# Relative attention: where the norm of a row is computed, VectorE or GpSimd

**Profile.** The page is one execution under the profiler, slowest core; times in us unless marked ns, Lnnn a source line. Parts: engine busy times, 40 slices in busy tenths (PEclk is TensorE's granted clock), DMA queues, the critical chain, the costliest instruction groups (busy, mean ns, idle before and its releaser), DMA issues. The chain is left out here.

```text
span 1299.4 us, 39678 instructions
## 1 busy us (share of the span) xinstructions
PE 1054.9 (81%) x11975; PEld 696.2 (54%) x11991; DVE 954.1 (73%) x3661; ACT 801.9 (62%) x1649; POOL 536.6 (41%) x738
## 2 busy tenths in 40 slices
PE   3788888865888788886897788888887758999998
PEld 1455555542444444443784555656565545666665
DVE  3799999954777776775564589998899648777764
ACT  2599999963777777774232688778786422433331
POOL 6899999922222222220100465656666800000000
PEclk9899999995999999998898899999999769999999
DMA  7100000002000000000220599888888440000000
GB/s 202 42 3 1 0 0 0 2 5 59 5 2 0 0 0 0 0 1 14 61 59 20 157 236 236 232 233 232 228 236 224 120 130 1 17 10 9 8 9 17
DMA packets 171539, 91.30 MB, mean 70 GB/s; under 512 B 8954, under 2 KB 169604, under 8 KB 171188
## 3 DMA queue, kind: packets, MB, share of 16 engines
q1 hardware_dynamic: 170388, 89.67, 25.4%
q10 hardware_dynamic: 1056, 0.48, 0.1%
HBM read 52.11 MB, written 38.01 MB: 69 GB/s over the span
## 5 line engine op out<-in xcount | busy, mean ns | idle before, releaser
L832 POOL TENSOR_TENSOR rr<-ms_eps,minus_half 128x16 f32<-128x16 f32 x64 | 186.5, 2932 | 21.1 <-DVE ms_eps L1034 21.0
L559 PE MATMUL psum<-identb,stacks 128*128 128x128 bf16 x1800 | 138.4, 224 | 47.2 <-DVE stacks L1185 13.2
L1175 DVE TENSOR_REDUCE rowmax<-psum 128x4 f32<-128x768 f32 x128 | 123.0, 961 | 57.0 <-PE psum L2167 57.0
L559 PEld LDWEIGHTS psum<-identb,stacks 128*128 128x128 bf16 x1800 | 111.5, 100 | 80.4 <-issue 39.0
L1380 DVE CUSTOM_DVE_ANT_0 summed<-psum,pos_score 128x128 f32<-128x128 f32 x512 | 117.8, 285 | 22.6 <-PE psum L2369 17.7
L1969 ACT ACTIVATE pos_rows<-psum 128x512 f32<-128x512 f32 x72 | 43.0, 597 | 137.3 <-PE psum L2553 129.6
L384 POOL TENSOR_TENSOR rstd<-vareps,minus_half 128x4 f32 (+1 forms) x16 | 16.8, 1050 | 251.4 <-DVE vareps L375 227.6
L2411 PE MATMUL psum<-consts,summed 128*128 128x128 f32 x512 | 84.0, 288 | 44.8 <-DVE summed L1386 42.9
L1855 ACT ACTIVATE probsT<-psum 128x512 f32<-128x512 f32 x128 | 76.5, 598 | 59.4 <-PE psum L654 40.7
L891 POOL TENSOR_TENSOR rest<-staged,stacks 128x128 f32<-128x128 f32 x32 | 13.7, 427 | 206.9 <-ACT stacks L542 206.9
L1386 DVE TENSOR_TENSOR summed<-summed,topmost 128x512 f32<-128x512 f32 x128 | 96.5, 754 | 3.4
(11 more groups left out here) (320 smaller groups left out, 2823.1 us busy)
## 6 DMA issues: line engine op xcount, KB each, us to landing
skew<-pos_rows SPq DMA_DIRECT2D x128, 258.0 KB, 3.9
pos_score<-skew SPq DMA_DIRECT2D x128, 256.0 KB, 4.1
ctxT<-in_ctx_dram SPq DMA_DIRECT2D x1, 2048.0 KB, 8.3
yT<-in_ctx_dram SPq DMA_DIRECT2D x32, 64.0 KB, 1.9
ctxT<-in_ctx_dram SPq DMA_DIRECT2D x32, 64.0 KB, 1.8
out_dram<-X SPq DMA_DIRECT2D x8, 256.0 KB, 2.3
pos_rows<-in_ctx_dram SPq DMA_DIRECT2D x25, 64.0 KB, 2.0
w_up<-in_L_ffn_w_e_dram SPq DMA_DIRECT2D x2, 512.0 KB, 6.5
```

The lines of the kernel that those rows point to most:

```text
L559: last = pe.transpose(turned[:, t, :], stacks[:, which, 2 * t:2 * t + 2, :].rearrange("s h k -> s (h k)"), identb[:, :])
L832: pool.tensor_tensor(out=rr[:, par, i * H:(i + 1) * H], in0=ms_eps[:, i * H:(i + 1) * H], in1=minus_half[:, 0:H], op=ALU.pow).then_inc(A.r ...
L1175: dve.tensor_reduce(rowmax[:, par, PT * r:PT * r + PT].rearrange("s (h b) -> s b h", b=2), B.max_space, AX.X, ALU.max, negate=True).then_i ...
```

**Starting point.**

| | before |
|---|---|
| time, median of 3 | 1308.64 us (1308.15 to 1314.52) |
| profiled execution | 1301.14 us, its span 1299.4 us |
| TensorE busy | 1054.9 us (81%) |
| VectorE busy | 954.1 us (73%) |
| ScalarE busy | 801.9 us (62%) |
| GpSimd busy | 536.6 us (41%) |
| relative attention, the loop | from about 740 to 1010 us of the span |

**Task.**

```python
def _layernorm(x, axis=-1, eps=1e-05):
    m = jnp.mean(x, axis=axis, keepdims=True)
    v = jnp.var(x, axis=axis, keepdims=True)
    return (x - m) / jnp.sqrt(v + eps)
...
    x = x + _L1_attn_ref(_layernorm(x, axis=-1), L1_attn_Wq, L1_attn_bq, L1_attn_Wk, L1_attn_bk, L1_attn_Wv, L1_attn_bv, L1_attn_Wp, L1_attn_bp, L1_attn_Wo, L1_attn_bo, L1_attn_u, L1_attn_v)
    x = x + _L1_xattn_ref(_layernorm(x, axis=-1), itok_S_0_31, ctx_1024)
```

**Patch.** VectorE keeps `bn_stats` and `bn_aggr` (`row_stats`); mean and variance go to one of two buffers, `meanvar2`. GpSimd subtracts the mean (to `centred`), adds epsilon, takes the power and multiplies (`row_norm`), in the place where it took the power alone. The one-element memset ahead of `bn_aggr` becomes a semaphore increment, and GpSimd's operations get one as well.

```diff
--- before.py
+++ after.py
@@ -212,6 +212,8 @@
         topmost = sb("topmost", [S, 2, PT])
         skew = [nc.dram_tensor(f"skew{i}", (H, S * (S + 1)), F32, kind="Internal").ap() for i in range(2)]
 
+        meanvar2 = sb("meanvar2", [S, 2, 2])
+        centred = sb("centred", [S, D])
         stats4 = sb("stats4", [S, 4, 6])
         meanvar4 = sb("meanvar4", [S, 2, 4, 2])
         meanvar8 = sb("meanvar8", [S, NB // 4, 4, 2])
@@ -323,6 +325,7 @@
          P.y, P.x, P.bqs, P.zeroed, P.pos, P.shift, P.padded, P.parts] = sems(
             "d", "proj q split v bias qT_ps qT kT_ps kT e es s add less p pT_ps o "
             "on aT_ps aT y x bqs zeroed pos shift padded parts")
+        P.centred, P.folded = k0.fold, 11
         P.skewed, P.placed = sems("d_skewed", "0 1 2 3"), sems("d_placed", "0 1 2 3")
         share_norm(P, 2 * NB + NB // 4)
         share_back(P, 2 * NB)
@@ -499,6 +502,34 @@
             wait(dve, q.aggr, prev + 1)
             wait(dve, q.rstd, prev)
             dve.tensor_scalar(vareps[:, :], meanvar[:, 1:2], LN_EPS, None, ALU.add).then_inc(q.var, 1)
+
+        def row_stats(dve, q, n, par):
+
+            wait(dve, q.aggr, q.base + n)
+            dve.bn_stats(stats[:, :], X[:, at(n), :]).then_inc(q.stats, 1)
+            wait(dve, q.stats, q.base + n + 1)
+            wait(dve, q.xn, q.base + n - 1)
+            dve.sem_inc(k0.carry, 1)
+            dve.bn_aggr(meanvar2[:, par, :], stats[:, :]).then_inc(q.aggr, 1)
+
+        def row_norm(pool, q, n, par):
+
+            wait(pool, q.aggr, q.base + n + 1)
+            wait(pool, q.xn, q.base + n)
+            pool.sem_inc(k0.carry, 1)
+            pool.tensor_tensor(out=centred[:, :], in0=X[:, at(n), :].rearrange("s a d -> s (a d)"), in1=meanvar2[:, par, 0:1].broadcast_to([S, D]),
+                               op=ALU.subtract).then_inc(q.centred, 1)
+            wait(pool, q.rstd, q.base + n)
+            pool.sem_inc(k0.carry, 1)
+            pool.tensor_scalar(vareps[:, :], meanvar2[:, par, 1:2], LN_EPS, None, ALU.add).then_inc(q.var, 1)
+            wait(pool, q.var, q.base + n + 1)
+            wait(pool, q.xn, q.base + n)
+            pool.tensor_tensor(out=rstd[:, :], in0=vareps[:, :], in1=minus_half[:, 0:1], op=ALU.pow).then_inc(q.rstd, 1)
+            wait(pool, q.rstd, q.base + n + 1)
+            wait(pool, q.centred, q.folded + n + 1)
+            wait(pool, q.xnT_ps, q.base + n)
+            pool.sem_inc(k0.carry, 1)
+            pool.tensor_tensor(out=xn[:, 0, :], in0=centred[:, :], in1=rstd[:, 0:1].broadcast_to([S, D]), op=ALU.mult).then_inc(q.xn, 1)
 
         def turn_xn(pe, q, n, free, free_count):
             wait(pe, q.xn, q.base + n + 1)
@@ -948,7 +980,7 @@
                     if left >= 3:
                         split(b + 3, Q)
                     if left >= 4:
-                        ln_rstd(pool, P, b + 4)
+                        row_norm(pool, P, b + 4, par)
                     if left >= 3:
                         split(b + 3, K)
                     if left >= 4:
@@ -958,13 +990,13 @@
                 pool.wait_ge(ld.d, LOADS_D)
                 pool.wait_ge(P.zeroed, 1)
                 for n in range(3):
-                    ln_rstd(pool, P, n)
+                    row_norm(pool, P, n, n % 2)
                     output_bias(n)
                     if n >= 1:
                         pool.wait_ge(P.split, splits(n, Q))
                         split(n, Q)
                         split(n, K)
-                ln_rstd(pool, P, 3)
+                row_norm(pool, P, 3, 1)
                 output_bias(3)
                 body_pairs(pool, body, tail=2)
 
@@ -1365,10 +1397,6 @@
                         wait(dve, P.split, splits(n, which) + 1)
                         other_parts(dve, which, operand_slots(which), P.split, splits(n, which) + 1)
 
-                def norm(n):
-                    ln_stats(dve, P, n, n)
-                    ln_apply(dve, P, n, n)
-
                 def add_max(n, par, r):
 
                     wait(dve, P.s, n * R + r + 1)
@@ -1390,7 +1418,7 @@
                     later = not isinstance(b, int) or b > 0
                     take_max(b, 1)
                     if left >= 4:
-                        ln_stats(dve, P, b + 4, b + 4)
+                        row_stats(dve, P, b + 4, par)
                     if left == 3:
                         stats_in_tail(dve, 0)
                         stats_in_tail(dve, 1)
@@ -1414,8 +1442,6 @@
                         stats_in_tail(dve, 6)
                     if later:
                         residual_y(dve, P, b - 1)
-                    if left >= 4:
-                        ln_apply(dve, P, b + 4, b + 4)
 
                 dve.wait_ge(ld.f, LOADS_F)
                 dve.wait_ge(F.zeroed, 2)
@@ -1424,17 +1450,17 @@
                 residual_h(0, 0)
                 residual_h(1, 1)
                 dve.wait_ge(C.x, 1)
-                norm(0)
+                row_stats(dve, P, 0, 0)
                 residual_h(2, 0)
                 residual_h(3, 1)
-                norm(1)
+                row_stats(dve, P, 1, 1)
                 parts_of(0)
                 residual_h(4, 0)
                 residual_h(5, 1)
-                norm(2)
+                row_stats(dve, P, 2, 0)
                 residual_h(6, 0)
                 residual_h(7, 1)
-                norm(3)
+                row_stats(dve, P, 3, 1)
                 dve.wait_ge(C.x, NB // 4)
                 add_max(0, 0, 0)
                 take_max(0, 0)
```

**Predicted.** VectorE was taken to bound the loop; about 0.65 us a body freed, capped near 0.45 by the ring, less 0.05 for stretched subtractions, gave 0.4 us for 28 bodies, 11 us: 1298 us, 1288 to 1310 in 8 of 10 cases.

**Effect.** New time over old: 1.0029, so close to no change.

| | before | after |
|---|---|---|
| time, median of 20 runs each | 1309.33 us (1305.05 to 1314.52) | 1313.62 us (1308.12 to 1320.42) |
| ratio of after to before, 95% interval | | 1.0029 (1.0017 to 1.0042) |
| profiled execution | 1301.14 us | 1319.24 us |
| last cell of the recurrence to first maximum subtraction | 41.5 us | 44.9 us |
| first to last maximum subtraction (the loop) | 295.9 us | 304.4 us |

The last three lines are worked out from the starts in the two timelines; the recurrence is the stage ahead of the relative attention, a cell is one of its steps, and a body is taken from its second maximum subtraction to that of the next body. The two profiled executions are 18 us apart where the medians are 4 us apart: one is quicker than its kernel's median, the other slower.

The account below looks back on a forecast made before the run.

Parts of the forecast that it names:

- VectorE bounds it: In the relative attention loop, VectorE, busy 36.41 of 40 us against TensorE's 34.57, sets the 9.08 us a body.
- VectorE sheds 0.65 us a body: In each loop body VectorE loses the apply (477 ns), epsilon add (153), carrier memset (59) and two handshakes: about 0.65 us.
- The ring: Loop path from `staged` through query split, GpSimd norm, transpose and projection back; closes in some 8.6 us, capping gain near 0.45.
- the 5.6 of the sum: In the ring, `staged` is written at 883.87 and the norm on GpSimd ends at 889.5.
- More overlap with GpSimd lengthens the maximum subtractions: In the loop, VectorE's maximum subtractions (677 ns at best, 980 at worst) stretch by perhaps 0.05 us a body.
- 0.4 us for each of 28 bodies, 11 us: Net gain in the relative attention loop: 0.4 us a body over 28 bodies, 11 us in all.
- The four norms ahead of the loop come out about even: In the prologue, moving the four norms to GpSimd was claimed to cost or win about nothing.
- The way to the slower side: Disturbed GpSimd operations make the ring 9.3 us, TensorE stalls at the transpose, 28 bodies add 0.25 each: 1316 us; slower 0.12.

**Why the prediction was wrong.**

The forecast was 1298 us, by 0.4 us a body in 28 bodies of the loop; measured were 1313.6 us beside 1309.3.

The main cause: the loop stands at 9.1 us a body between two limits that lie close together, VectorE's order of work and the trip of the position scores through DRAM and back, and the change lifts only the first. Each body moves 2.1 MB out and back. The kernel before did that at 232 GB/s with the DMA engines 0.87 busy, and no profile with all those bytes came above 236 GB/s in a window of 40 us of the loop; by these two figures an estimate for the trip alone is 8.9 us a body, and 9.3 at the 227 GB/s of the changed kernel. Leaving the apply of the norm out of VectorE's loop, with nothing added to GpSimd, gave 1305.5 us beside 1306.5, a ratio of 0.9991 (0.9970 to 1.0013): nothing. Reading back half of the heads, a quarter of the bytes less, left the kernel before at 9.085 us a body and brought the changed kernel to 8.54 us and 1293.2 us in all, 9.5 us below the other with the same bytes gone. The gain is there as soon as the bytes are not.

Point by point:

- "VectorE bounds it": true of the kernel before, but it was taken as the only bound, and this step failed. VectorE was 36.41 of 40 us busy and nothing waited long for a transfer, so the DMA share of 0.87 in the same row was passed over. An engine that hardly idles says which wait ends last now, not what comes next once it is relieved. The Trainium skill says of throughput, in "Perfetto Trace Analysis", section "DMA Optimizations", that DMAs under 2 KB carry a large overhead per transfer and saturate the memory less well. The trip's rows of 512 bytes are of that kind; that this is what keeps the trip below 236 GB/s is not shown by any run here, since larger pieces were not tried.
- VectorE sheds 0.65 us a body: roughly right. The three operations taken off it add to 0.69 us, but parts of them ran beside their neighbours: with half of the heads read back, VectorE's busy time fell from 8.20 to 7.68 us a body (180.54 of 200 us at 9.085 a body, 179.87 at 8.538), and the body by 0.55.
- The ring (`staged`, the split of the queries, the norm, the turn, the projection, `staged` again) closes through GpSimd in some 8.6 us and caps the gain near 0.45 us: the body did settle at 8.54 us where the bytes were fewer, but by luck, not by the ring. There the norm was done 5.1 us after `staged` was begun instead of the 5.6 of the sum, the turn led back to `staged` in 2.8, so the ring took 7.9 us, and `xn` lay ready 0.45 to 0.85 us before TensorE turned it. VectorE was still 179.87 of 200 us busy there, so its own order of work is the likely limit at 8.54 as well; no run isolates it.
- More overlap with GpSimd lengthens the maximum subtractions: it did not. They took 677/692/980 ns (least, median, most) before and 679/693/974 after, and their mean fell from 758 to 719 ns. The Trainium skill ("SBUF — State Buffer", section "SBUF: two separate sides") says that VectorE and GpSimd share a pair of ports as an exclusive lock; the odd operation that takes 0.3 to 0.45 us longer than its median on either engine agrees with that, and by the means the change did not make it dearer for VectorE.
- "0.4 us for each of 28 bodies, 11 us": this sum was the forecast, and the loop returned none of it. With the four norms ahead of the loop put back on VectorE and only the loop changed, the kernel took 1307.9 us beside 1305.6, a ratio of 1.0020 (1.0003 to 1.0036). In the changed kernel each transfer took longer to land (5.4 us out and 4.8 back instead of 3.9 and 4.1), and VectorE, which had not waited for one before, waited for them: 10.4 us of 200, about 0.5 us a body.
- "The four norms ahead of the loop come out about even": false, a term mis-sized at zero. There nothing hides a handshake. For the first row, `bn_stats` to the end of `xn` took 1.9 us before and 3.0 us after (rows below). Over eleven profiles the stretch from the recurrence's last cell to the first maximum subtraction grew from 40.8 to 44.0 us, 3.2 us. With these four norms alone moved, the kernel took 1310.9 us beside 1305.6, part of that loss in the loop behind them. How the 4.3 us between the two medians divide between these norms and the loop is not settled: with the changed loop alone 2.4 us were lost, and the intervals overlap.
- The way to the slower side had been put down to disturbed GpSimd operations and a stall at the transpose. The time came out near its 1316 us, by another way: the GpSimd operations ran at their undisturbed medians, 401, 222 and 401 ns, and in all but one of 17 bodies of the changed kernel's profile `xn` was ready 0.8 us or more before its turn.

The norm of the first row ahead of the loop, before and after:

```profile
698.34 0.29 DVE L493 BATCH_NORM_STATS2 stats<-X 128x6 f32<-128x128 f32 x1
699.89 0.35 DVE L606 TENSOR_SCALAR xn<-X,meanvar,rstd 128x128 f32<-128x128 f32 x1 [0.86 <-POOL rstd L601]
...
700.38 0.29 DVE L509 BATCH_NORM_STATS2 stats<-X 128x6 f32<-128x128 f32 x1
702.96 0.40 POOL L532 TENSOR_TENSOR xn<-centred,rstd 128x128 f32<-128x128 f32 x1 [0.20 <-POOL rstd L527]
```

What stays open: the loop has two courses, an orderly one with even bodies of 9.08 us, as in the profile of before, and a disordered one with uneven bodies in which transfers land later, as with only the four norms ahead of the loop moved (9.27 us). Why the transfers of the disordered course move fewer bytes with busier engines (227 GB/s at a share of 1.02, against 233 at 0.87 in the orderly one, 780 to 980 us) is not known. Writes and reads overlapping more is a guess that no run here isolates. How often an execution falls into it is not known either; that the medians of before, 1305.6 to 1309.3 us, lie above its orderly profile of 1301.1 us suggests often.

**What to carry to other kernels.**

Before you relieve the engine that hardly idles, divide the bytes of one body by the period you hope for, and compare the rate with the highest that the trace holds over several bodies: at the 8.68 us that 0.4 us less a body would give, this loop needs 243 GB/s, where no window of 40 us showed over 236. (Windows of 10 us reach 240 to 248 in the same traces, so take long ones.) A DMA share near 0.9 with no wait for a transfer is a warning and not a proof, since one kernel here ran well at 0.91; a kernel that leaves a part of the bytes out shows in one run whether it binds. In the filling stage ahead of a loop an added handshake is on the path: here such a change cost 3.2 us before the loop had begun, and it could pay only inside the loop.

**What was not expected of the hardware.**

Almost the same loop (one semaphore increment a body apart) ran either strictly periodically (9.07 to 9.09 us in all of bodies 4 to 27 of before) or irregularly at 9.27 us, with the four norms ahead of it changed; what tips it is not shown beyond these two profiles. In the irregular course the packets occupy the DMA engines longer for fewer bytes: a share of 0.98 at 227 GB/s there, 0.87 at 233 before (780 to 980 us).

The granted TensorE clock stood at its upper level, 2.4 GHz, from 740 to 1000 us before. After, it fell to the lower one, 1.2 GHz, for 3.4 us at 801.6 and again at 863.0 us, behind stretches in which TensorE was busy 5.47 of 7 us and 5.07 of 8 (6.83 and 6.67 in the same stretches before); that is the 0.96 in two of its windows. It is not what made the loop irregular: with the four norms alone changed the clock stayed up from 740 to 980 us, and the bodies still took 9.27 us.

Rows of 516 bytes and rows of 512 bytes that start at multiples of 512 in SBUF went to DRAM at the same pace: bodies of 9.29 and 9.28 us, both in the irregular course. Reading back half of each row (256 bytes) was as good as reading back half of the rows, 8.54 us both.
